# Moving a first half's attention from f16 pairs to f32 row tiles, and the lane border with it

**Trace summary.** One profiled execution on the slowest core, in us unless ns is written; L12 is line 12 of the kernel. 1 busy time (PEld: TensorE's weight loads), 2 busy tenths in 40 slices (PEclk: granted clock), 3 DMA queues, 4 the chain that ended last, 5 costly groups with the idle time before them and its releaser, 6 DMA issues.

```text
span 3797.5 us, 112181 instructions
## 1 busy us (share of the span) xinstructions
PE 2953.9 (78%) x44524; PEld 2280.8 (60%) x44524; DVE 2100.2 (55%) x5626; ACT 1089.7 (29%) x2279; POOL 721.5 (19%) x815
## 2 busy tenths in 40 slices
PE   1778778778778778778778788899999998867763
PEld 1456555555555555555555565677777777756662
DVE  5666666666666666666666665344444444433334
ACT  2333333333333333333333332111111111114431
POOL 4212212212222212212212211111111111102210
PEclk9779889889889989989889888888888888889997
DMA  4111111111111111111111102000000000027777
GB/s 143 34 36 34 33 41 33 33 41 33 33 40 34 33 41 33 36 39 32 42 32 32 46 28 82 13 14 12 12 12 12 12 12 13 16 78 224 226 208 213
DMA packets 105241, 201.38 MB, mean 53 GB/s; under 512 B 13336, under 2 KB 41504, under 8 KB 103968
## 3 DMA queue, kind: packets, MB, share of 16 engines
q1 hardware_dynamic: 93728, 173.85, 15.3%
q0 software_dynamic: 6528, 17.87, 1.2%
q10 hardware_dynamic: 4608, 4.20, 0.3%
HBM read 167.51 MB, written 28.35 MB: 52 GB/s over the span
## 4 chain that ended last, share of the span: by engine, by line
PE 66%; DVE 18%; issue 8%; DMA 4%; ACT 3%; DVEq 0%; SPq 0%; POOL 0%; POOLq 0%; ACTq 0%
PE ps L356 17%; PE ps L1169 9%; PE ps L1241 5%; PE ps L717 4%; PE ps L734 4%; PE ps L1214 3%; PE ps L1496 3%; DVE mem L1073 3%; DVE neg_max L1068 3%; PE ps L713 2%; PE ps L738 2%; DMA y_pairs<-mem,pair_u 2%; PE ps L784 2%; PE ps L1505 2%; PE ps L1234 2%
## 5 line engine op out<-in xcount | busy, mean ns | idle before, releaser
L356 PE MATMUL ps<-mem 128*128 128x32 f16 (+3 forms) x5196 | 473.0, 245 | 40.0 <-DVE mem L1775 36.0
L356 PEld LDWEIGHTS ps<-mem 128*128 128x128 f16 x5196 | 391.0, 98 | 95.1 <-DVE mem L1775 36.1
L1169 PE MATMUL ps<-xt,mem 128*128 128x128 f32 x3072 | 367.5, 278 | 14.7 <-ACT xt L1268 14.7
L1169 PEld LDWEIGHTS ps<-xt,mem 128*128 128x128 f32 x3072 | 352.1, 193 | 24.3 <-ACT xt L1268 22.0
L1073 DVE RECIPROCAL mem<-ps 128x64 f32<-128x64 f32 x256 | 142.5, 557 | 279.3 <-PE ps L738 279.3
L436 POOL TENSOR_TENSOR mem<-mem 128x514 f16<-128x514 f32 x136 | 159.2, 1172 | 561.1 <-ACT mem L431 561.1
L791 ACT ACTIVATE mem<-ps 128x512 f32<-128x512 f32 (+3 forms) x320 | 178.8, 559 | 258.0 <-PE ps L356 129.2
L1089 POOL TENSOR_TENSOR rstd<-var_eps,neg_half 128x1 f32<-128x1 f32 x128 | 70.2, 548 | 865.5 <-DVE var_eps L905 865.5
L850 ACT ACTIVATE mem<-ps 128x512 f32<-128x512 f32 x256 | 152.1, 594 | 284.1 <-PE ps L717 284.1
L1241 PE MATMUL ps<-mem 128*128 128x256 f32 x512 | 198.4, 571 | 44.7 <-DVE mem L1358 44.7
L685 PE MATMUL ps<-mem 64*128 64x257 f32 x1024 | 164.7, 422 | 49.9 <-DVE neg_max L1068 49.9
(11 more groups left out here) (266 smaller groups left out, 5882.8 us busy)
## 6 DMA issues: line engine op xcount, KB each, us to landing
mem<-in_experts SPq DMA_DIRECT2D x72, 512.0 KB, 3.7
mem<-in_ctx_t SPq DMA_DIRECT2D x136, 257.0 KB, 3.6
mem<-in_ctx_n SPq DMA_DIRECT2D x136, 256.0 KB, 2.9
mem<-in_experts SPq DMA_DIRECT2D x72, 259.0 KB, 2.8
mem<-x_sorted SPq DMA_DIRECT2D x72, 128.5 KB, 2.2
mem<-y_pairs SPq DMA_DIRECT2D x32, 256.0 KB, 3.9
x<-in_x_tok SPq DMA_DIRECT2D x34, 128.0 KB, 2.0
x_mid<-x SPq DMA_DIRECT2D x32, 128.0 KB, 1.7
```

The source lines that it names most:

```text
L356: last = pe.matmul(dst, a, b, start=start and i == 0 and j == 0, stop=stop and i == n - 1 and j == 2)
L1169: last = pe.matmul(dst[:, i * P:(i + 1) * P], w2(name, C, n)[:, kc, oc * P:(oc + 1) * P], xt_f[:, kc], start=(kc == 0), stop=(kc == 1))
```

**Old kernel.**

| | us |
|---|---|
| median of 3 runs | 3797.93 (3792.13 to 3812.2) |
| the profiled execution, its own time | 3799.34 |
| its span, first to last instruction | 3797.5 |
| PE busy in the span | 2953.9 (78%) |
| DVE busy | 2100.2 (55%) |
| ACT busy | 1089.7 (29%) |
| POOL busy | 721.5 (19%) |
| chain that ended last: PE, DVE | 66%, 18% |

**Task.**

```python
x = x + xattn(layernorm(x), ctx)          # layer 0: one head of 256 features, softmax over 257 context rows
x = x + attn(layernorm(x))                # layer 0: 16 heads of 16 features, causal, 32 keys
x = x + ffn(layernorm(x))                 # layer 0: activations rounded to -128..127, weights to -1..1, 256 -> 1024 -> 256
x = x + xattn(q=ctx, kv=layernorm(x))     # as called, x + L1(ctx, layernorm(x)): queries from layernorm(x), 16 heads of 16
x = x + attn(layernorm(x))                # layer 1: 16 heads of 64
x = x + moe(layernorm(x))                 # 8 experts, two per token, and a shared expert
```

**Modification.**

**f32 instead of pairs.** `by_feature` and `by_token` replace `product` for q0, qbk, y1, qk, v, self_y and a1: one f32 matmul where three f16 matmuls stood. In the profile each f32 matmul is two instructions. The weights of these products stay f32 in memory; only xkv (keys and values of lattn) is still split, and q0 for s1.

**Self attention on row tiles.** A parity mask (`qe`: one DVE and one ACT instruction) replaces the head masks. The scores begin with two matmuls that write the causal bias, then 32 f32 matmuls on 32 rows and 64 columns each add to them. DVE normalises before the transposition (`p2_norm`). The outputs are 32 f32 matmuls on tiles of 32 x 32, and two ACT and two DVE instructions pick the even and the odd heads (`sel2`).

**Context.** The natural rows are loaded as f32 straight to where a1 reads them. The loads wait for the lane's previous a1, and a1 for the loads.

**Clamps and the border.** `xq` and `hq` lose the pass that clips at -128. The steps from gate times up to `hq` move from `vector2` to `vector1`, so that part 2 begins with the turning of hq. ORDER is written anew for all three parts; of it the diff shows one line.

```diff
-VECTOR_CHAIN = {1: 38, 2: 23, 5: 6, 6: 16}
+VECTOR_CHAIN = {1: 32, 2: 13, 5: 6, 6: 16}
...
     "first": dict(
-        tensor=("yyyoyoyoyoyoooyoyoyoooooyoooooooyooooooyooooyooyoooooyoyyyy"),
+        tensor=("ooyoyyooyooyoyoyoooooyoooooyyooyoooyoyooyoooooyoyyyooyoooo"),
...
-        def product(pe, dst, pairs, start=True, stop=True):
+        def product(pe, dst, pairs):
...
+        def by_feature(pe, dst, weight, act, chunks):
 
             for i, oc in enumerate(chunks):
+                for kc in range(C):
+                    last = pe.matmul(dst[:, i * P:(i + 1) * P], weight[:, kc, oc * P:(oc + 1) * P], act[:, kc], start=(kc == 0), stop=(kc == 1))
             return last
...
             def load_n(sp, new, b, first=False):
 
-                if b >= 2 or not first:
-
-                    sp.wait_ge(s[f"ctx_n_gpsimd{lane}"], total(new, NB, b - 1))
-                sp.dma_start(stage_n[:, b % 2, :], ctx_n[bass.ds(source(new, first), 1), b].rearrange("t p n -> (t p) n")).then_inc(s[f"n_in{b % 2}_{lane}"], 16)
+                if not first and b == 0:
+                    sp.wait_ge(*at(previous(new), "a1_ps"))
+                sp.dma_start(ctx_nf[:, b].rearrange("p m d -> p (m d)"), ctx_n[bass.ds(source(new, first), 1), b].rearrange("t p n -> (t p) n")).then_inc(
+                    s[f"n_in{lane}"], 16)
...
-                feature_major(pe, ps[:, 1], "q0t", D, xt, range(C)).then_inc(*did("q0_ps"))
+                by_feature(pe, ps[:, 1], w1("q0t", C, D), xt, range(C)).then_inc(*did("q0_ps"))
...
-                need("pt1_lo")
-                need("cl_lo")
-                need("np_lo", NB)
+                need("pt1_f")
+                pe.wait_ge(s[f"l_in{lane}"], total(t, 16, 16))
+                pe.wait_ge(s[f"n_in{lane}"], total(t, 64, 64))
                 for c in range(C):
                     cols = slice(c * P, (c + 1) * P)
-                    product(pe, ps[:, 2, cols], [((ctx_lp[:, 0, cols], ctx_lp[:, 1, cols]), (pt1[:, 0, 256:384], pt1[:, 1, 256:384]))], stop=False)
+                    pe.matmul(ps[:, 2, cols], ctx_lf[:, cols], pt1[:, 256:384], start=True, stop=False)
                     for b in range(NB):
                         for m in range(2):
                             toks = slice(m * P + SEQ * b, m * P + SEQ * (b + 1))
-                            last = product(pe, ps[:, 2, c * P + SEQ * b:c * P + SEQ * (b + 1)],
-                                           [((ctx_np[:, 0, b, m, cols], ctx_np[:, 1, b, m, cols]), (pt1[:, 0, toks], pt1[:, 1, toks]))],
-                                           start=False, stop=(b == NB - 1 and m == 1))
+                            last = pe.matmul(ps[:, 2, c * P + SEQ * b:c * P + SEQ * (b + 1)], ctx_nf[:, b, m, cols], pt1[:, toks],
+                                             start=False, stop=(b == NB - 1 and m == 1))
...
+                for j in range(2):
+                    pe.matmul(ps[:, 2 + j, 0:D], identb[:, :], causal_b[:, :].unsqueeze(1).to_broadcast([P, 8, SEQ]), start=True, stop=False)
+                for c in range(C):
+                    for b in range(NB):
+                        for r in range(4):
+                            rows = slice(SEQ * r, SEQ * (r + 1))
+                            last = pe.matmul(ps[64 * (r % 2):64 * (r % 2) + 64, 2 + r // 2, c * P + SEQ * b:c * P + SEQ * (b + 1)],
+                                             qe[rows, c, b].rearrange("p e q -> p (e q)"), qk_f[rows, 2 + c, SEQ * b:SEQ * (b + 1)],
+                                             start=False, stop=(c == 1 and b == NB - 1))
...
+                for c in range(C):
+                    for r in range(4):
+                        for b in range(NB):
+                            keys, feats = slice(SEQ * b, SEQ * (b + 1)), slice(c * P + SEQ * r, c * P + SEQ * (r + 1))
+                            last = pe.matmul(ps[SEQ * r:SEQ * (r + 1), b, 64 * c:64 * c + 64], v2[keys, feats],
+                                             pt2[keys, 2 * (r // 2) + c, 64 * (r % 2):64 * (r % 2) + 64], start=True, stop=True)
                 last.then_inc(*did("o2_ps"))
...
+                need("sel2_act", 2)
+                for c in range(C):
+                    opv = op[:, c].rearrange("p (b q) -> p b q", b=NB)
+                    dve.scalar_tensor_tensor(opv, ps[:, :, 64 * c + SEQ:64 * c + 2 * SEQ], parity[:, 1:2], opv, ALU.mult, ALU.add).then_inc(*did("sel2"))
                     yield
...
-                dve.tensor_scalar(xq, xq, -128.0, None, ALU.max).then_inc(*did("xq"))
-                yield
-                assert made[0] == VECTOR_CHAIN[1], made[0]
-
-            def vector2(dve, t):
-                made, need, then, pause, lo, normalise, normalised_t, _ = vector_steps(dve, t, 2)
                 for i in range(2):
                     cols = slice(512 * i, 512 * (i + 1))
                     need("tanh", i + 1)
...
-                yield from then(dve.tensor_scalar(hq, rq3, ROUND, 127.0, ALU.subtract, ALU.min))
-                dve.tensor_scalar(hq, hq, -128.0, None, ALU.max).then_inc(*did("hq"))
-                yield
+                dve.tensor_scalar(hq, rq3, ROUND, 127.0, ALU.subtract, ALU.min).then_inc(*did("hq"))
+                yield
+                assert made[0] == VECTOR_CHAIN[1], made[0]
+
+            def vector2(dve, t):
...
-            for j in range(W_SLOTS):
-                dve.wait_ge(s["w_hi"], j + 1)
-                cols = slice(W_CHUNK * j, W_CHUNK * (j + 1))
-                dve.tensor_tensor(wp[:, 1, cols], w_stage[j], wp[:, 0, cols], ALU.subtract).then_inc(s["w_split"], 1)
-            dve.wait_ge(s["w_split"], W_SLOTS)
+            dve.wait_ge(s["w_hi"], 1)
+            dve.tensor_tensor(xkv_flat[:, 1], xkv_stage, xkv_flat[:, 0], ALU.subtract).then_inc(s["w_split"], 1)
```

More of the change, by code:

```diff
@@ L290, in bcol, with w1 @@
             return bias[:, a:b]
[L292 to L299 removed]
+        def w1(name, k, n):
+            a = W1_AT + W_AT[0][name]
+            return mem[:, a:a + k * n].rearrange("p (k n) -> p k n", k=k)
         def w2(name, k, n):
@@ L507, in sync1 @@
                 for b in range(2):
-                    load_n(sp, new, b)
-                    yield
-                for b in range(2):
                     load_t(sp, new, b)
@@ L514, in sync1 @@
                 yield
+                for b in range(NB):
+                    load_n(sp, new, b)
+                    yield
                 load_x(sp, new)
                 yield
-                for b in range(2, NB):
-                    load_n(sp, new, b)
-                    yield
             def sync2(sp, t):
@@ L603, in tensor1 @@
[L603 to L614 removed]
+                need("v2_f")
@@ new lines, in scalar1 @@
+                yield from act_copy(act, t, xt[:, :, :].rearrange("p c n -> p (c n)"), ps[:, 0, 0:D], "xt1_f", "xt_ps1")
+                act.wait_ge(*at(t, "q0_ps"))
+                for c in range(C):
+                    act.activation(q0[:, 0, c], ps[:, 1, c * P:(c + 1) * P], ACT.Identity, bias=qk_bias[:, c:c + 1]).then_inc(*did("q0_hi"))
+                    yield
+                act.wait_ge(*at(t, "exp_bias1"))
+                act.activation(probs, ps[:, 0, 0:KEYS], ACT.Exp, bias=small[:, 3:4], accum_out=small[:, 4:5]).then_inc(*did("exps1"))
@@ new lines, in scalar1 @@
+                yield
+                yield from act_copy(act, t, v2, ps[:, 0, 0:D], "v2_f", "v_ps")
+                act.wait_ge(*at(t, "self_shift"))
+                act.activation(s2, s2, ACT.Exp, scale=16 ** -0.5).then_inc(*did("self_p"))
+                yield
+                yield from act_copy(act, t, pt2.rearrange("p g n -> p (g n)"), ps[:, 1, :], "pt2_f", "self_pt")
+                act.wait_ge(*at(t, "o2_ps"))
+                for c in range(C):
+                    act.activation(op[:, c].rearrange("p (b q) -> p b q", b=NB), ps[:, :, 64 * c:64 * c + SEQ], ACT.Identity,
+                                   scale=parity[:, 0:1], bias=bcol("bv0")[:, c:c + 1]).then_inc(*did("sel2_act"))
+                    yield
@@ L957, in vector1 @@
                 need("x_1")
-                yield from normalised_t(2, x[:, :])
+                yield from normalised(2, x[:, :])
                 need("qk_ps")
@@ L978, in vector1 @@
-                yield
-                for b in range(NB):
-                    ins = dve.tensor_scalar(vblk.rearrange("p l g b d -> p (l g) b d")[:, :, b, :],
-                                            v2.rearrange("p l (g d) -> p (l g) d", g=GROUPS), quad[:, b:b + 1], None, ALU.mult)
-                    if b < NB - 1:
-                        yield from then(ins)
-                ins.then_inc(*did("self_v"))
+                s2v = s2.rearrange("p (j n k) -> p j n k", j=2, k=SEQ)
+                psv = ps[:, 2:4, 0:D].rearrange("p j (n k) -> p j n k", k=SEQ)
@@ L1163, in transpose_x @@
                 pe.wait_ge(*at(t, f"xt{n}_f"))
-            def by_feature(pe, dst, name, n, chunks):
-                for i, oc in enumerate(chunks):
```

(8 more changed lines are left out.)

442 lines of the change are left out of this document (148 added, 294 removed).

**Estimate beforehand.** TensorE's work plus idle was taken to set the half trip: 57.4 + 9.3 = 66.7 us, 4.6 less; over 31 half trips 143 us, plus 6 of setup, off 3799.3 gives 3650 us, range 3540 to 3765.

**Effect.** New time over old: 0.957, so faster.

The changed kernel takes 3636.17 us (median of 5 runs, 3629.78 to 3676.49), the kernel before 3797.93; the ratio is 0.957, with a 95% interval of 0.952 to 0.961. The prediction was 3650.

What follows compares the result with a forecast made beforehand.

Steps and rivals of the forecast that it cites:

- TensorE's work: TensorE's busy time per half trip: 56.0, plus 2.5 at full speed, less 1.1 for leaving the slow stretch, gives 57.4 us.
- its idle time: TensorE's waits per half trip: seven remaining waits sum to 9.3 us, where it idled 15.3 before.
- f32 prices: Products moved from f16 to f32 on TensorE, priced from profile rows: +2.5 us a half trip, bounds −0.6 and +11.
- rival C: a1's weight loads on TensorE are not hidden: 11.2 us instead of 4.3, half trip 73.6, 3864 us; chance 0.09.
- rival D: TensorE's clock holds at 2.4 GHz at the lane border: half trip 63.0, 3536 us; chance 0.15.
- Gate and up: These FFN matmuls move from the slow stretch behind the border into the loop at clock 0.99: −1.7 us a half trip.
- The border: TensorE's waits for xn, xt, xq and hq at the lane border set to nothing, other TensorE work covering them.
- rival B: TensorE's idle time mostly stays, 12.5 us a half trip through a misplaced order: 69.9, 3750 us; chance 0.14.
- The idle terms: TensorE's waits per half trip: y4 2.5, hq's copy 1.3, loop 2.5, normalising 1.2, tanh 0.4, maxima 0.6, y1/last columns 0.8.
- The selection at 0.48: VectorE's selection of heads before y4 takes 0.48 us, not 1.33, without a GpSimd pass beside it; otherwise +26 us.
- Setup: Before the first product, one VectorE split is left and small casts go: −6 us, bounds 0 and −10.
- The second half: Reordering moves two products and small steps with nothing added: 0 ± 10 us over its 32 trips.

Runs made afterwards that it cites:

- second profile: The changed kernel run and profiled again with nothing altered, beside the kernel before: half trip 65.71 us, ratio 0.955 to the kernel before.

**Why the prediction was right, and where its steps were off.**

- **The half trip:** 66.7 forecast, 66.26 measured (65.71 in the second profile). TensorE's work was to be 57.4 and is 58.3, its idle time 9.3 and is 8.0. That the sum is nearer than its two parts is luck: they are off in opposite directions.
- **f32 prices:** near their rows. a1 took 4.0 (4.3 forecast), qk 2.05 (1.88), the scores 1.13 and their bias 0.39 (1.25 together), the outputs 0.84 (0.97). The f32 rows with eight and with 128 columns (0.128 and 0.117 an instruction) were the right guide for a1; rival C, weight loads that nothing hides, is out at 0.11.
- **The low clock:** the stretch behind the border is still there, and so rival D did not come. s1 left it (0.85 us, 1.48 before); y4, ffn_out and the first values product are in it, and that product took 2.24 us, while the same at full speed takes 1.47. The granted clock at the border and after it:

```profile
1035.00:1045.00 10.00, 6.54 (x29) 4.52 (x30) 4.09 (x15) 1.41 (x3) 1.34 (x3) 0.50 0.22 69
1045.00:1055.00 10.00, 10.00 (x108) 9.07 (x106) 3.64 (x12) 4.22 (x10) 0.48 (x1) 0.99 0.01 2
```

- **Gate and up, the step that failed in the work:** the sum took 1.7 us off for them, as if the loop always had the full clock. In four of the nine half trips between 1000 and 1600 us (six of nine in the second profile) it has not: some 55 us behind the border comes a second stretch of low clock, 6.8 us long, with six of their eight matmuls in it, which then take 2.74 us and not 1.47. That alone is 1.27 x 4 / 9 = 0.6 of the 0.9 us by which the work came out longer. TensorE had been busy for 6.33 of the 8 us ahead of it:

```profile
1026.19 1.47 PE L583 MATMUL ps<-mem 128*128 128x512 bf16 x6
...
1093.43 2.74 PE L583 MATMUL ps<-mem 128*128 128x512 bf16 x6
```

```profile
1081.60:1089.60 8.00, 6.33 (x176) 4.52 (x174) 5.40 (x18) 2.46 (x5) 1.64 (x2) 1.00 0.02 4
1089.60:1096.40 6.80, 6.59 (x68) 3.48 (x68) 2.40 (x8) 2.64 (x5) 1.13 (x1) 0.50 0.00 0
```

- **The border:** waits for x, xt, xq and hq at nothing, as set. The experiment with the border back shows that this was the step which carried the forecast: without it TensorE idles 12.0 us a half trip, where rival B had set 12.5. The idle terms: 2.0 for y4 (2.5), 1.12 for hq's copy (1.3), 2.5 in the loop (2.5), 1.0 for softmax and the exp behind it (1.2 + 0.4), 0.5 for maxima (0.6), none for y1 and the last columns (0.8). Missing in my sum was TensorE's turn of the loop, 0.9.
- **The selection at 0.48:** right, and the experiment with GpSimd beside it bears out the reason given.
- **Setup:** −12.7 and not −6. I let TensorE wait for one split still; but the product of Wq and Wk reads f32 weights and needs none, and it began at 44.56 where it was 58.6 before:

```profile
44.56 2.05 PE L358 MATMUL ps<-mem 128*128 128x256 f32 x4 [22.21 <-DVE mem L1635]
```

- **The second half:** its trips are (3133.6 − 2166.2) / 31 = 31.2 us, 31.6 before, so −12 us in place of 0, but it starts later against the last store, and from there to its last load are 5 us more. Why its trips are shorter was not tried.
- **What made the gain** is more than my sum names. The border took the waits for x and hq away; of the lighter VectorE, which I had only as cover, 4.8 us are worth 2.5 us a half trip in the changed kernel. Neither is separate from the other: with the old border the same passes cost 4.7, namely 1.5 that thirteen short writes in their places cost too and 3.2 more (75.96 − 72.79). The clock moves with both, and its share is not parted from theirs.

**What to carry to other kernels.**

With two lanes and orders written by hand, look where an engine's passes stand and not only how many there are: the same 4.8 us of passes cost 2.5 us a half trip with the border moved and 4.7 with it put back. Before removing instructions from a less loaded engine, find whether it is waited for; the two clamps were worth some 0.75 us a half trip before the border moved, and nothing could be seen of them after. And where a half trip's time is work plus waits on TensorE, look at the granted clock of every experiment: hq turned ahead of y4 left the waits as long as they were and gave 1.9 us by a higher clock, while a1 issued twice cost 5.95 us where its own time is 4.0.

**What the runs showed of the hardware that was not expected.**

- **A loop's turn costs when the loop's program is long.** Behind the branch that turns its loop VectorE stalled for 2.7 to 3.1 us in every kernel whose trip has 405 or more VectorE instructions in the trace (464 before, 436 without the clamps, 406 and 405 with thirteen passes or writes), and for 0.2 with 343 to 356, the changed kernel's 348 among them. Thirteen writes of 0.06 us each brought it back. (The expectations count the rows of the whole program instead.) TensorE shows 1.8 us on average in every second half trip in the changed kernel. What limit lies between 356 and 405, and in what it is counted, stays open. The Trainium skill, page "Advanced Engine Details and Errata", section "ISA Cache", gives two cache lines of 256 instructions; that this is the limit, no run here shows.
- **The clock also falls without a wait.** With a1 twice, ten us of a TensorE that was busy all the time, with 8 busy us ahead of them, were granted at 0.51. Of the 19 stretches of low clock that begin between 1000 and 1600 us of this kernel, nine are such, with no gap in them or in the 8 us before; in the changed kernel two of 13 are.
